# Attention and a sparse expert layer in one kernel: an earlier row table, gates on another engine, integer compares and other orders where the two meet

## The chip, the cores and the metric

The kernel runs on one core of one Trainium2 chip. The metric is the device time of one execution in microseconds. Five engines work side by side, each through its own queue of instructions in program order: TensorE (PE, with its weight loads as PEld), VectorE (DVE), ScalarE (ACT), GpSimd (POOL) and SyncE (SP). They wait for one another on semaphores. VectorE, ScalarE and GpSimd compute elementwise; GpSimd also sends and returns rows by indirect DMA, and SyncE issues most of the plain transfers.

## The reference

Input `x` is 8 sequences of 128 tokens with 128 channels, in float32. There are four stages, with a residual after the second and the fourth:

```python
h = einsum('bsd,bdh->bsh', x, W[cat]) + b[cat][:, None]          # a matrix chosen per sequence
q, k, v = heads(h @ Wq.T + bq), heads(h @ Wk.T + bk), heads(h @ Wv.T + bv)   # 16 heads of 8
scores = (q @ Wq_lsr) @ (k @ Wk_lsr).T / sqrt(32)                # causal
x = x + merge(softmax(scores) @ v) @ Wo.T + bo
du = zX * second_diff(x, along channels) + zY * second_diff(x, along tokens) + zR * x * (1 - x)
top_vals, top_idx = top_k(du @ Wg, 2); probs = softmax(top_vals)  # 2 of 8 experts per token
y_e = (silu(du @ W1[e]) * (du @ W2[e])) @ W3[e]                  # hidden width 256
x = x + sum over the 2 chosen e of probs_e * y_e
```

## The kernel before

**Attention.** A loop of 16 steps, two per sequence (`STEPS`), each with half of the heads: `scores`, row maxima on VectorE, 8 exponentials on ScalarE, transposed probabilities (`transpose_probs_half`), and `weigh_values`. TensorE's order is written by hand; so are those of the other engines.

**Routing, by units.** The sequences go on in five units, `UNIT`: three pairs, then sequence 6 alone (unit 3) and sequence 7 alone (unit 4). For each unit, in this chain: `norm_y` (VectorE) and `project_out`, or `start_residual` and `end_residual` (TensorE); `first_residual`; `channel_terms` (GpSimd), for unit 4 `last_reaction` (ScalarE) and `last_terms` (VectorE); `laplace_tokens` (TensorE); `diffuse_along` and `diffuse` (VectorE), which write `du` into `pay`; `transpose_du` and `score_experts` (TensorE, with `copy_duT` on ScalarE between); `rank_experts` (VectorE: the two best experts, as one-hot rows in `chosen_b`); `positions` (TensorE: how many tokens stand ahead in each expert's region); `find_places` (VectorE: row numbers `place_i`); and `send_tokens` (GpSimd: two indirect DMAs per sequence scatter the rows, with the token's number and gate, into `sorted_du`). `tanh_gap` on ScalarE and `carry_gates` on GpSimd compute the gates, 0.25 plus or minus a quarter of a tanh. Units 0 and 1 are routed inside the attention loop.

**Experts, by tiles.** 25 tiles of 128 rows follow: the first 8 (`FIRST`) hold rows of the first four sequences, tiles 8 to 15 (one per expert) and 16 to 24 those of the rest. Which expert a tile belongs to and where its rows start is computed on VectorE into `expert_tab` and `row_tab`. SyncE reads `row_tab` into registers (`tile_rows`, L490) and loads the tile (`load_tile`, L494); TensorE reads `expert_tab` into a register (`load_expert`, L1614). Per tile: `turn_x` transposes the rows (for groups of tiles, `SIZES`), `round_x` (ScalarE) and `rest_of_x` (VectorE) split them in a high and a low part, `expert_up` is three matmuls, `tanh_tile`, `silu` and `gate_hidden` make the hidden tile, `turn_hidden` and `copy_turned` transpose it, `expert_down` is the last matmul, `weigh_tile` applies the gate, and `return_tile` (GpSimd) scatters the result into `y_lines`. TensorE's loop at tile t runs `expert_up(t)`, `expert_down(t-2)`, `turn_hidden(t-1)`.

**The turn** is the stretch between the two: units 2, 3 and 4 are routed while tiles 0 to 2 start. SyncE's part there is:

```python
            for t in range(1, FIRST):
                load_tile(t, tile_rows(t, 1)[0])

            sp.wait_ge(rows_known, 2)                 # tabulate_second, on VectorE
            rows = tile_rows(FIRST, E)                # eight register loads
            sp.wait_ge(du_out[1], 16 * TOPK * HALF)   # all sends of units 2 to 4
            for t in range(E):
                load_tile(FIRST + t, rows[t])
```

Of the kernel before, what the change touches and what calls it, by code (L numbers as in the profile page):

```python
# [5 lines left out]
def adaln_attention_reaction_moe(  # L6
# [31 lines left out]
    I32 = mybir.dt.int32  # L38
# [45 lines left out]
    with ctx:  # L84
        def sb(name, shape, dt=F32):
            return ctx.enter_context(nc.sbuf_tensor(name, shape, dt))
# [4 lines left out]
        def sem(name):  # L91
            return ctx.enter_context(nc.semaphore(name))
# [27 lines left out]
        expert_i = sb("expert_i", [T, 4, E], I32)  # L120
        expert_f = sb("expert_f", [T, 4, E])
        before_b = sb("before_b", [T, T], BF16)
# [61 lines left out]
        top_i = sb("top_i", [T, 2, 8], U32)  # L184
        top_f = sb("top_f", [T, 2, 2])
        gap = sb("gap", [T, 2])
        gap_t = sb("gap_t", [T, 2])
        chosen_b = sb("chosen_b", [T, PAIRS, 4, E], BF16)
        place = sb("place", [T, 4, E])
# [82 lines left out]
        fill_out = sem("fill_out")  # L272
        zero_out = sem("zero_out")
        c_token = sem("c_token")
        c_token_f = sem("c_token_f")
# [63 lines left out]
        index_done = sem("index_done")  # L339
        index_f = sem("index_f")  # L340
        chosen_done = sem("chosen_done")
# [199 lines left out]
        def _(pool):  # L541
# [83 lines left out]

            def number_tokens():
                pool.iota(token_i[:, :], pattern=[[TOPK, HALF * T]], base=TOPK * HALF * T, channel_multiplier=0)\
                    .then_inc(c_token, 1)
                pool.wait_ge(c_token, 1)
                pool.tensor_copy(token_f[:, :], token_i[:, :]).then_inc(c_token_f, 1)  # L630
# [111 lines left out]
            channel_terms(3)  # L742
            carry_gates(2)
            send_tokens(2)
            carry_gates(3)
            send_tokens(3)
            carry_gates(4)
            send_tokens(4)

# [5 lines left out]
        def _(act):  # L755
# [96 lines left out]
            def tanh_gap(u):  # L852
                act.wait_ge(gap_done, u + 1)
                if u:

                    act.wait_ge(pay_gate, min(u, 3))
                nc.scalar.activation(gap_t[:, slots_of(u)], gap[:, slots_of(u)], ACT.Tanh, scale=0.5).then_inc(gap_tanh, 1)

            def round_x(g):
                act.wait_ge(x_tr, g + 1)  # L860
                if g >= 2:

                    act.wait_ge(uv_done, first_tile(g - 1))
                n = SIZES[g]
                nc.scalar.activation(duT_hi[:, g % 2, 0:n, :],  # L865
                                     turned_x_bank(g)[:, 0:T * n].rearrange("d (n s) -> d n s", n=n),
                                     ACT.Copy).then_inc(x_hi, 1)
# [54 lines left out]
            copy_duT(2)  # L922
            copy_probsT_half(STEPS - 1, 0)
            spread_inverses(B - 1)
            first_residual(3)
            copy_probsT_half(STEPS - 1, 1)
            copy_invT(4)
            tanh_gap(2)
            repeat_du(2)
            first_residual(4)  # L930
            last_reaction()
            round_x(0)
            round_x(1)
            copy_duT(3)
            repeat_du(3)
            tanh_tile(0)
            copy_duT(4)
            tanh_gap(3)
            round_x(2)
            for t in range(1, TILES + 2):  # L940
                if t == 2:
                    tanh_gap(4)
                if t == FIRST:
                    round_x(SECOND)
                if t < TILES and t != FIRST:
                    tanh_tile(t)
                if t >= 2:
                    weigh_tile(t - 2)
                if t == FIRST:
                    tanh_tile(t)  # L950
                    round_x(SECOND + 1)
                if t - 1 < TILES:
                    copy_turned(t - 1)
                if t == 1:
                    repeat_du(4)
                for g in range(3, GROUPS):
                    if g not in (SECOND, SECOND + 1) and t == turn_after(g):
                        round_x(g)
# [3 lines left out]
        def _(dve):  # L962
# [91 lines left out]
            def rank_experts(u):  # L1054
# [12 lines left out]
                for b in range(here.start, here.stop):  # L1067
                    last = nc.vector.max_index(top_i[:, b, :], top8[:, b, :], logits[:, b, :])
                last.then_inc(index_done, 1)
                dve.wait_ge(index_done, u + 1)  # L1070
                nc.vector.tensor_copy(top_f[:, here, :], top_i[:, here, 0:2]).then_inc(index_f, 1)
                dve.wait_ge(index_f, u + 1)
                nc.vector.tensor_tensor(chosen_b[:, pair_of(u), blocks(u), :], expert_f[:, 0:TOPK * n, :],
                                        top_f[:, here, :].rearrange("t b (k a) -> t (b k) a", a=1)
                                        .to_broadcast([T, TOPK * n, E]), ALU.is_equal).then_inc(chosen_done, 1)

# [193 lines left out]
            nc.vector.tensor_copy(part_f[:, :], part_i[:, :]).then_inc(cast_done, 1)  # L1270
            nc.vector.tensor_copy(expert_f[:, :, :], expert_i[:, :, :]).then_inc(cast_done, 1)
            dve.wait_ge(cast_done, 3)
            nc.vector.tensor_scalar(onehot[:, :], cat_f[:, :], part_f[:, 0:1], None, ALU.is_equal)\
# [89 lines left out]
            rank_experts(2)  # L1363
            find_places(2)
            norm_y(4)
            diffuse_along(3)
            diffuse(3)
            last_terms()
            rest_of_x(0)
            diffuse_along(4)  # L1370
            diffuse(4)
            rest_of_x(1)
            rank_experts(3)
            silu(0)
            gate_hidden(0)
            find_places(3)
            rank_experts(4)
            rest_of_x(2)
            for t in range(1, TILES):
# [7 lines left out]
                gate_hidden(t)  # L1387
                if t == 3:
                    tabulate_second()
                if t == 4:  # L1390
# [20 lines left out]
        def _(pe):  # L1411
# [370 lines left out]
            end_residual(3)  # L1782
            weigh_values(STEPS - 2)
            transpose_inverses(4)
            positions(2)
            laplace_tokens(3)
            weigh_values(STEPS - 1)
            turn_x(0)
            turn_x(1)
            start_residual(4)  # L1790
            end_residual(4)
            experts[0] = load_expert(0)
            experts[1] = load_expert(1)
            transpose_du(3)
            laplace_tokens(4)
            expert_up(0, experts[0])
            score_experts(3)
            transpose_du(4)
            pe.wait_ge(in_w3, 16)
            for t in range(1, TILES + 2):  # L1800
# [12 lines left out]
                if t == FIRST:  # L1813
                    expert_up(t, experts[t])
                    turn_x(SECOND + 1)
                if t == 1:
                    score_experts(4)
                    positions(3)
                if t - 1 < TILES:
                    turn_hidden(t - 1)  # L1820
                if t - 3 >= TILES - BACK:
                    bring_back(t - 3 - TILES + BACK)
                if t == 1:
                    turn_x(2)
                    positions(4)
                for g in range(3, GROUPS):
# [29 lines left out]
```

## Time and profile before

| | |
|---|---|
| median of 3 runs | 134.25 us (134.2 to 136.52) |
| profiled execution | 135.42 us, its span from first to last instruction 133.7 us |
| busy: TensorE, VectorE, ScalarE, GpSimd | 92%, 75%, 68%, 68% of the span |
| mean granted clock of TensorE | 0.982 of full |

The times of all rows count from the start of the span. A row's number in front of an operation is its start, the next its duration. Matmuls are pipelined, so neighbouring rows of TensorE overlap. Idle time ahead of an instruction stands in square brackets with what ended it. L numbers are lines of the kernel before.

### The profile page before, as it was taken

The numbers are of one execution on the slowest core, as the hardware profiler recorded it, in microseconds if no ns is written. First come the engines' busy times: TensorE is split into PE (matmuls) and PEld (weight loads), VectorE is DVE, ScalarE is ACT, GpSimd is POOL, SyncE is SP. The second block draws the span as 40 slices with busy tenths as digits, with TensorE's granted clock in tenths as the row PEclk, the third lists the DMA queues.
The fourth block names the chain that finished last, engine by engine and source line by source line (L and its number), as shares of the span: only waits on it lengthen the run. The fifth ranks groups of instructions, "written<-read, shape, count | busy, mean of one in ns | idle before, by whom it ended". The sixth has DMA issues, their size and how long they took to land.

```text
span 133.7 us, 3689 instructions
## 1 busy us (share of the span) xinstructions
PE 123.1 (92%) x1059; PEld 87.2 (65%) x1059; DVE 99.6 (75%) x287; ACT 91.2 (68%) x388; POOL 90.3 (68%) x163
## 2 busy tenths in 40 slices
PE   5969999899999999999999968898799999999980
PEld 5948554455665666576657846786568887887970
DVE  4955587988799998897999669566956574889542
ACT  0140889999689899989799653376648786776510
POOL 6989799999976569975791466667552664765000
PEclk9999999999999999999999999689999999999997
DMA  2658999889999900011112231111253331151152
GB/s 55 168 172 237 273 197 309 235 311 299 299 304 301 299 7 0 5 40 40 44 44 59 51 80 60 40 34 50 77 160 91 103 104 43 40 163 40 48 157 78
DMA packets 14269, 17.09 MB, mean 128 GB/s; under 512 B 2084, under 2 KB 12968, under 8 KB 14153
## 3 DMA queue, kind: packets, MB, share of 16 engines
q1 hardware_dynamic: 11321, 14.06, 35.3%
q0 software_dynamic: 1504, 2.24, 6.8%
q10 hardware_dynamic: 1424, 0.56, 1.5%
q8 instruction: 9, 0.15, 0.4%
q14 instruction: 11, 0.09, 0.3%
HBM read 13.31 MB, written 9.85 MB: 173 GB/s over the span
## 4 chain that ended last, share of the span: by engine, by line
PE 65%; DMA 10%; issue 7%; SPq 4%; DVE 4%; ACT 4%; POOL 4%; POOLq 0%; DVEq 0%; ACTq 0%
PE ps_s L1471 12%; PE ps_t L1487 11%; PE ps_m L1505 7%; PE ps_t L1659 4%; PE ps_s L1467 4%; POOL y_lines L712 4%; DMA x_nat<-in_x_dram 3%; PE ps_s L1634 3%; SPq L490 3%; PE ps_s L1638 2%; DMA y_lines<-w_nat,x_tiles 2%; PE ps_s L1635 2%; ACT probs L833 2%; DMA w_nat<-y_lines 2%; PE ps_s L1604 2%
## 5 line engine op out<-in xcount | busy, mean ns | idle before, releaser
L833 ACT ACTIVATE probs<-ps_s,neg_max 128x128 f32<-128x128 f32 x128 | 45.9, 428 | 3.1 <-DVE neg_max L965 2.9
L833 ACT ACTIVATION_READ_ACCUMULATOR probs<-ps_s,neg_max 128x1 f32 x128 | 33.5, 268 | 0.0
L712 POOL DMA_INDIRECT y_lines<-w_nat,x_tiles x21 | 20.7, 983 | 13.6 <-issue 8.1
L965 DVE TENSOR_REDUCE neg_max<-ps_s 128x4 f32<-128x512 f32 x32 | 20.8, 684 | 5.1 <-PE ps_s L1471 4.8
L705 POOL DMA_INDIRECT sorted_du<-pay,place_i x16 | 15.8, 986 | 6.9 <-issue 3.5
L1471 PE MATMUL ps_s<-k_slot,qT 32*128 32x512 f32 x64 | 18.0, 640 | 0.0
L1659 PEld LDWEIGHTS ps_t<-w_sb,hiddenT 128*128 128x128 f32 x100 | 14.1, 196 | 6.0 <-issue 4.0
L1487 PE MATMUL ps_t<-ident,probs 128*128 128x128 f32 x128 | 17.9, 279 | 0.0
L1659 PE MATMUL ps_t<-w_sb,hiddenT 128*128 (+1 forms) x100 | 17.2, 295 | 0.4 <-issue 0.4
L1197 DVE SCALAR_TENSOR_TENSOR cond_w_sb<-cond_w_sb,ps_s 128x256 f32<-128x256 f32 x25 | 10.4, 416 | 8.1 <-ACT cond_w_sb L873 8.1
L973 DVE COPY probsT<-ps_t 128x512 f32<-128x512 f32 x25 | 15.9, 666 | 0.4 <-PE ps_t L1487 0.2
L1487 PEld LDWEIGHTS ps_t<-ident,probs 128*128 128x128 f32 x128 | 13.9, 141 | 3.3 <-issue 2.7
L873 ACT ACTIVATE cond_w_sb<-ps_s 128x256 f32<-128x256 f32 x25 | 9.6, 384 | 8.9 <-PE ps_s L1638 8.6
L885 ACT ACTIVATE w_nat<-ps_t,x_tiles 128x128 f32<-128x128 f32 x24 | 8.8, 368 | 5.8 <-PE ps_t L1659 4.7
L1634 PE MATMUL ps_s<-w_hi,duT_hi 128*128 (+1 forms) x25 | 12.3, 494 | 0.4 <-ACT duT_hi L865 0.3
L1505 PEld LDWEIGHTS ps_m<-probsT,v_pad 128*32 128x32 f32 x256 | 6.1, 109 | 8.1 <-issue 7.0
L653 POOL TENSOR_TENSOR w_lo<-w_nat,w_hi 128x256 fp32r<-128x256 f32 x16 | 11.2, 730 | 0.2
L1204 DVE TENSOR_TENSOR hidden<-cond_w_sb,ps_s 128x256 f32<-128x256 f32 x25 | 10.5, 420 | 0.8
L1505 PE MATMUL ps_m<-probsT,v_pad 128*32 128x128 f32 x256 | 10.3, 278 | 0.2 <-issue 0.2
L1638 PE MATMUL ps_s<-w_hi,duT_lo 128*128 (+1 forms) x25 | 10.2, 407 | 0.0
L1635 PE MATMUL ps_s<-w_lo,duT_hi 128*128 (+1 forms) x25 | 10.1, 403 | 0.0
L1681 PE MATMUL ps_u<-ident 128*128 128x128 f32 x30 | 6.0, 366 | 1.6 <-POOL ident L544 1.6
(289 smaller groups left out, 256.5 us busy)
## 6 DMA issues: line engine op xcount, KB each, us to landing
sorted_du<-blank_rows SPq DMA_DIRECT2D x1, 5850.0 KB, 22.1
w_nat<-in_L_ffn_W_dram SPq DMA_DIRECT2D x2, 1024.0 KB, 8.8
x_tiles<-sorted_du SPq DMA_DIRECT2D x25, 65.0 KB, 1.8
w_nat<-y_lines SPq DMA_DIRECT2D x4, 256.0 KB, 2.8
x_nat<-in_x_dram SPq DMA_DIRECT2D x2, 256.0 KB, 3.8
y_lines<-x_tiles SPq DMA_DIRECT2D x1, 512.0 KB, 6.7
cond_w_sb<-in_L_cond_W_dram SPq DMA_DIRECT2D x6, 64.0 KB, 2.8
out_dram<-x_nat SPq DMA_DIRECT2D x3, 128.0 KB, 1.8
```

The lines of the kernel that those rows point to most:

```text
L705: pool.indirect_dma_start(out=sorted_du, out_offset=bass.IndirectOffsetOnAxis(ap=place_i[:, b // 2, i:i + 1], axis=0), in_=pay[:, b, k, :] ...
L712: pool.indirect_dma_start(out=y_lines, out_offset=bass.IndirectOffsetOnAxis(ap=x_tile(t)[:, D:D + 1].bitcast(I32), axis=0), in_=y_tile(t), ...
L833: last = nc.scalar.activation(probs[:, n % 3, i, :], ps_s[z][:, T * i:T * i + T], ACT.Exp, bias=neg_max[:, z, i:i + 1], accum_out=row_sum[ ...
L965: nc.vector.tensor_reduce(neg_max[:, n % 2, QC * i:QC * i + QC], s_bank(n, i).rearrange("i (c j) -> i c j", c=QC), AX, ALU.max, negate=True)\
L973: nc.vector.tensor_copy(probsT[:, n % 2, QC * i:QC * i + QC, :], ps_t[:, 512 * i:512 * i + 512].rearrange("j (c i) -> j c i", c=QC)).then_ ...
L1471: last = mm(s_bank(n, i), qT[tile, b, :], k_slot[tile, b, :, :], start=False, stop=True, skip_group_check=True)
L1487: last = nc.tensor.transpose(ps_t[:, T * c:T * c + T], probs[:, n % 3, c, :], ident[:, :])
L1505: last = mm(ps_m[32 * c:32 * c + 32, T * (b % 2):T * (b % 2) + T], v_pad[:, QC * b + c, 32 * r:32 * r + 32], probsT[:, z, QC * i + c, :], ...
L1634: mm(uv_bank(t), duT_hi[:, g % 2, j, :], w_hi, start=True, stop=False)
L1635: mm(uv_bank(t), duT_hi[:, g % 2, j, :], w_lo, start=False, stop=False)
L1638: mm(uv_bank(t), duT_lo[:, g % 2, j, :], w_hi, start=False, stop=True).then_inc(uv_done, 1)
L1659: last = mm(y_bank, hiddenT[:, t % 2, c, :], w3_sb[:, of_expert(e), c, :].rearrange("h a d -> h (a d)"), start=c == 0, stop=c == 1)
```

## The change

- **Row table early.** `tabulate_second` moves on VectorE from the end of tile 3 to just behind `find_places(2)`.
- **Last gates on ScalarE.** `carry_gates` of units 2, 3 and 4 becomes two ScalarE activations each (Identity, scale plus or minus 0.25, bias a column `quarter` that GpSimd fills early); GpSimd only sends.
- **Registers of the first experts.** `load_expert(0)` and `load_expert(1)` move from behind `end_residual(4)` to behind `weigh_values(14)` and `weigh_values(15)`.
- **Choices compared as integers.** `rank_experts` compares `top_i` with `expert_i`, both int32, and the cast to `top_f` goes, as does `expert_f`.
- **Other orders at the turn,** on TensorE, ScalarE and VectorE.

```diff
 # gpsimd, number_tokens and the main order
+                pool.memset(quarter[:, :], 0.25).then_inc(c_quarter, 1)
...
-            carry_gates(2)
-            send_tokens(2)
-            carry_gates(3)
-            send_tokens(3)
-            carry_gates(4)
-            send_tokens(4)
+            for u in range(2, 5):
+                send_tokens(u)
 # scalar
+            def carry_gates(u):
+                act.wait_ge(gap_tanh, u + 1)
+                act.wait_ge(c_quarter, 1)
+                for k, sign in enumerate((0.25, -0.25)):
+                    last = nc.scalar.activation(pay[:, batches(u), k, D + 1:D + 2],
+                                                gap_t[:, slots_of(u)].rearrange("t (b a) -> t b a", a=1),
+                                                ACT.Identity, bias=quarter[:, 0:1], scale=sign)
+                last.then_inc(pay_gate, 1)
...
             copy_probsT_half(STEPS - 1, 0)
+            copy_probsT_half(STEPS - 1, 1)
             spread_inverses(B - 1)
             first_residual(3)
-            copy_probsT_half(STEPS - 1, 1)
             copy_invT(4)
             tanh_gap(2)
+            carry_gates(2)
             repeat_du(2)
+            round_x(0)
+            round_x(1)
             first_residual(4)
             last_reaction()
-            round_x(0)
-            round_x(1)
             copy_duT(3)
+            tanh_tile(0)
             repeat_du(3)
-            tanh_tile(0)
+            tanh_gap(3)
             copy_duT(4)
-            tanh_gap(3)
-            round_x(2)
             for t in range(1, TILES + 2):
                 if t == 2:
                     tanh_gap(4)
+                    carry_gates(4)
...
+                if t == 1:
+                    round_x(2)
+                    carry_gates(3)
                 if t - 1 < TILES:
                     copy_turned(t - 1)
 # vector, rank_experts and the main order
-                nc.vector.tensor_copy(top_f[:, here, :], top_i[:, here, 0:2]).then_inc(index_f, 1)
-                dve.wait_ge(index_f, u + 1)
-                nc.vector.tensor_tensor(chosen_b[:, pair_of(u), blocks(u), :], expert_f[:, 0:TOPK * n, :],
-                                        top_f[:, here, :].rearrange("t b (k a) -> t (b k) a", a=1)
-                                        .to_broadcast([T, TOPK * n, E]), ALU.is_equal).then_inc(chosen_done, 1)
+                nc.vector.tensor_tensor(chosen_b[:, pair_of(u), blocks(u), :].rearrange("t (b k) e -> t b k e", k=TOPK),
+                                        expert_i[:, 0:TOPK * n, :].rearrange("t (b k) e -> t b k e", k=TOPK),
+                                        top_i[:, here, 0:2].bitcast(I32).rearrange("t b (k a) -> t b k a", a=1)
+                                        .to_broadcast([T, n, TOPK, E]), ALU.is_equal).then_inc(chosen_done, 1)
...
             find_places(2)
+            tabulate_second()
             norm_y(4)
             diffuse_along(3)
             diffuse(3)
+            rest_of_x(0)
+            rest_of_x(1)
             last_terms()
-            rest_of_x(0)
             diffuse_along(4)
             diffuse(4)
-            rest_of_x(1)
             rank_experts(3)
             silu(0)
             gate_hidden(0)
             find_places(3)
+            rest_of_x(2)
             rank_experts(4)
-            rest_of_x(2)
...
                 if t == 1:
                     find_places(4)
                 gate_hidden(t)
-                if t == 3:
-                    tabulate_second()
 # tensor
             weigh_values(STEPS - 2)
+            experts[0] = load_expert(0)
             transpose_inverses(4)
             positions(2)
+            weigh_values(STEPS - 1)
+            experts[1] = load_expert(1)
             laplace_tokens(3)
-            weigh_values(STEPS - 1)
             turn_x(0)
             turn_x(1)
             start_residual(4)
             end_residual(4)
-            experts[0] = load_expert(0)
-            experts[1] = load_expert(1)
             transpose_du(3)
+            expert_up(0, experts[0])
             laplace_tokens(4)
-            expert_up(0, experts[0])
             score_experts(3)
-            transpose_du(4)
             pe.wait_ge(in_w3, 16)
             for t in range(1, TILES + 2):
...
                 if t == 1:
+                    transpose_du(4)
+                    turn_x(2)
+                    positions(3)
                     score_experts(4)
-                    positions(3)
+                if t == 2:
+                    positions(4)
+                    pe.wait_ge(x_lo, 3)
+                    keep_busy(4, x_bank)
                 if t - 1 < TILES:
                     turn_hidden(t - 1)
...
-                if t == 1:
-                    turn_x(2)
-                    positions(4)
```

## Rows read from the trace of the kernel before

**Rows 1.** Windows: PE, PEld, DVE, ACT, POOL busy (instructions), granted clock, DMA, GB/s.

```profile
76.50:86.50 10.00, 8.02 (x65) 6.12 (x65) 7.43 (x38) 3.69 (x16) 7.11 (x13) 0.90 0.19 53
78.00:79.00 1.00, 0.30 (x3) 0.11 (x2) 0.36 (x2) 0.62 (x3) 0.88 (x1) 1.00 0.28 67
83.00:84.00 1.00, 0.19 (x2) 0.00 (x0) 0.90 (x9) 0.77 (x3) 0.19 (x2) 1.00 0.20 67
84.00:85.00 1.00, 0.96 (x12) 0.85 (x13) 0.73 (x3) 0.45 (x3) 0.86 (x1) 0.71 0.00 0
86.00:87.00 1.00, 1.00 (x6) 0.90 (x5) 0.08 (x1) 0.38 (x1) 0.47 (x3) 0.50 0.20 67
96.00:97.00 1.00, 0.29 (x3) 0.08 (x1) 0.96 (x5) 0.64 (x2) 0.63 (x1) 1.00 0.54 131
```

**Rows 2.** Chain of waits: start, duration, what (76 to 97 us).

```profile
76.61 0.57 PE ps_m L1505 x16
...
78.31 1.01 issue
...
84.43 0.28 PE ps_m L1576 x7
...
84.88 0.73 PE ps_s L1634
...
86.46 0.85 PE ps_t L1659 x4
...
87.74 0.56 PE ps_s L1604 x4
...
90.43 0.08 DVE row_tab L1139
...
90.52 0.27 SPq L490
...
95.08 1.80 DMA x_tiles<-sorted_du
```

**Rows 3.** Timeline of TensorE, 84 to 100 us.

```profile
84.04 0.39 PE L1572 MATMUL ps_m<-base_f,ones_f 1*128 1x16 f32 x2 [0.85 <-DVE chosen_b L1073]
...
95.83 0.38 PE L1650 MATMUL ps_s<-ident,hidden 128*128 128x128 f32 x2
96.92 0.33 PE L1604 MATMUL ps_s<-ident,x_tiles 128*128 128x128 f32 x1 [0.71 <-DMA x_tiles<-sorted_du]
...
99.33 0.50 PE L1634 MATMUL ps_s<-w_hi,duT_hi 128*128 128x512 f32 x1 [0.31 <-ACT duT_hi L865]
```

**Rows 4.** SyncE's queue waits: us in total, times, longest.

```profile
SPq L490 <- DVE row_tab L1139: 11.9, 1, 11.9
```

**Rows 5.** Register loads of TensorE's queue, 76 to 80 and 82.4 to 86 us: ns.

```profile
L1614 PEldq TENSOR_LOAD <-expert_tab x2: 317/404/491, 77.6 to 78.5; - x2
...
L1614 PEldq TENSOR_LOAD <-expert_tab x1: 298/298/298, 84.4 to 84.4; - x1
```

**Rows 6.** GpSimd's timeline at the last two sends, and landing of all sends.

```profile
87.31 0.99 POOL L705 DMA_INDIRECT sorted_du<-pay,place_i  x1 [0.81 <-POOL pay L693]
88.61 0.97 POOL L705 DMA_INDIRECT sorted_du<-pay,place_i  x1 [0.30 <-issue]
...
DMA to landing us min/median/max: 2.3/2.3/3.1
```

**Rows 7.** Timeline of VectorE: unit 3's cast and compare, the second hidden tile.

```profile
81.32 0.17 DVE L1071 CAST top_f<-top_i 128x2 f32<-128x2 uint32 x1
81.52 0.18 DVE L1073 TENSOR_TENSOR chosen_b<-expert_f,top_f 128x16 bf16<-128x16 f32 x1
...
85.53 0.41 DVE L1204 TENSOR_TENSOR hidden<-cond_w_sb,ps_s 128x256 f32<-128x256 f32 x1
```

**Rows 8.** Timeline of ScalarE: a tanh on one column, a hidden tile's copy.

```profile
84.24 0.21 ACT L857 ACTIVATE gap_t<-gap 128x1 f32<-128x1 f32 x1
...
96.30 0.38 ACT L880 ACTIVATE hiddenT<-ps_s 128x256 f32<-128x256 f32 x1
```

More of the change, by code:

```diff
@@ L120, in adaln_attention_reaction_moe @@
         expert_i = sb("expert_i", [T, 4, E], I32)
-        expert_f = sb("expert_f", [T, 4, E])
         before_b = sb("before_b", [T, T], BF16)
@@ L184, in adaln_attention_reaction_moe @@
         top_i = sb("top_i", [T, 2, 8], U32)
-        top_f = sb("top_f", [T, 2, 2])
         gap = sb("gap", [T, 2])
         gap_t = sb("gap_t", [T, 2])
+        quarter = sb("quarter", [T, 1])
         chosen_b = sb("chosen_b", [T, PAIRS, 4, E], BF16)
@@ L273, in adaln_attention_reaction_moe @@
         zero_out = sem("zero_out")
+        c_quarter = sem("c_quarter")
         c_token = sem("c_token")
@@ L339, in adaln_attention_reaction_moe @@
         index_done = sem("index_done")
-        index_f = sem("index_f")
         chosen_done = sem("chosen_done")
@@ L1270, in _ @@
             nc.vector.tensor_copy(part_f[:, :], part_i[:, :]).then_inc(cast_done, 1)
-            nc.vector.tensor_copy(expert_f[:, :, :], expert_i[:, :, :]).then_inc(cast_done, 1)
-            dve.wait_ge(cast_done, 3)
+            dve.wait_ge(cast_done, 2)
             nc.vector.tensor_scalar(onehot[:, :], cat_f[:, :], part_f[:, 0:1], None, ALU.is_equal)\
```

## The prediction

> **What bounds the kernel now.** The page's strip of engines shows TensorE over 90% busy almost everywhere, so I looked for the stretches where it isn't, or where it works slowly. Windows of one microsecond give the place: in 78 to 79 us it is busy 0.30, in 83 to 84 us 0.19, in 96 to 97 us 0.29; and in 84 to 88 us it looks fully busy, but at a granted clock of 0.71, then 0.50, the lower of its two levels, 1.2 GHz [rows 1]. That is the turn from attention to the experts (77 to 90 us) and the step from the first eight tiles to the second eight (96 us). The diff touches little else.
>
> The chain of waits then says what ends last in each. At 78.31 it has 1.01 us "issue": the two register loads of `load_expert(0)` and `(1)`, with nothing in flight behind them. From 84.88 to 88.30 it runs through TensorE at half clock: `expert_up(2)`, `expert_down(0)`, `turn_hidden(1)`, `turn_x(3)`. From 90.52 it lies on SyncE: the eight register loads of the second row table, 4.56 us up to the first tile transfer at 95.08, and the transfer, 1.80 us [rows 2]. SyncE had waited 11.9 us for that table, which VectorE wrote at 90.43 in one short instruction, though its input `front` is complete before `rank_experts(2)` in VectorE's order [rows 2, 4]. TensorE paid 0.71 us at 96.92 for it, and 0.31 us at 99.33 [rows 3]. After that TensorE sets the pace of the tiles up to the last return, so what the tile loop gains at its start I carry to the end in full.
>
> **The change part by part.** I count in the time of the profiled run.
>
> Row table early. `tabulate_second` moves to just after `find_places(2)`, about 77 us; SyncE is free from 78.6 us (90.5 less the 11.9 of the wait [rows 4]), so its eight register loads run from 78.6 to 83.2, under its wait for the second half's sends. Tile 8 is then released by the sends. The last of these starts at 88.61 now, an estimate of 88.0 after the change (next part); with 2.3 us to land (3.1 at most) and 1.80 us to load, tile 8 stands in SBUF at 92.2 to 93.0 [rows 2, 6]. TensorE asks for it at about 96.1 now, or 94.5 once the turn is shorter: 1.5 us to spare or more, so the wait is gone. What is late next: `turn_hidden(6)` ended at 96.21, ScalarE copied it until 96.68, and `expert_down(6)`, which follows `turn_x(4)` in TensorE's order, needs that copy [rows 3, 8]. It comes behind `turn_x(4)`, 96.92 and 0.33, so at about 97.2 now, and can't come before 96.75. So of the 0.71 us only 0.45 comes back; the following `expert_up(8)`, tanh, `round_x(5)` chain keeps its own length. **Term: -0.45** (-0.3 to -0.8, the larger if the 0.31 at 99.33 goes as well). VectorE pays 0.15 us ahead of `norm_y(4)`, hidden while it would wait for the values of the last step.
>
> Gates on ScalarE, for units 2 to 4. GpSimd loses two instructions a unit, and with them the restart: a send began 0.81 us after the last gate, where one behind another send follows after 0.30 [rows 6]. With some 0.35 us for the two gates themselves that is up to 0.9 us a unit. Unit 4's sends will however wait for `place_i`, which comes no earlier than now (below), so the end of the sends moves by 0.6, not by 2.5; and since tile 8 has slack, none of it reaches the end. ScalarE pays six small ACTIVATEs; the trace has no Identity with a tile as its bias on one column, the nearest row is the tanh on one column at 0.21 us [rows 8], so 0.2 to 0.3 each. Behind the first pair stand `repeat_du(2)` and `round_x(0)`, behind the second `copy_turned(0)`, behind the third `tanh_tile(2)`. Six of them are 1.2 to 1.8 us, and ScalarE was busy 3.7 of the 10 us from 76.5 to 86.5 [rows 1]; that covers them. Term 0; bounds 0 and +0.3, one gate that lands ahead of a step on the chain.
>
> Integer compare. One CAST and its step disappear from each `rank_experts`: 81.32 to 81.52, 0.2 us [rows 7]. The compare reads int32 where it read float; no row shows that form, the nearest is the float one at 0.18. It stands on the chain to `positions` for units 3 and 4; I count 0.2 for each there, in the orders at the turn, and between 0 and 0.3 as the bounds.
>
> Register loads. The load itself takes 0.30 to 0.49 us; with what the queue does around it, two take 77.6 to 79.32, 0.85 each. One starts at 84.4 while the matmuls issued ahead of it run until 86.46, and costs nothing there [rows 2, 5]. So the queue runs ahead, by at least the 12 matmuls of `positions(4)` and `expert_up(2)` and their weight loads, some 22 instructions, that were then outstanding. `weigh_values` is 16 matmuls with 16 weight loads in 0.57 us [rows 2], 0.018 each. A load behind it is hidden if the queue holds all of it; with 22 in hand it has 0.4 us of cover and shows up to 0.45. Bounds for both loads: 0 to +0.9; I take 0.25, nearer to hidden, because the row at 84.4 is one of full cover. The Trainium skill, TensorE: Matmul & The Clock Gate, Part 1 on the array and its queue depths, gives TensorE a queue of 64 instructions; by that both would be fully hidden and the sum 0.25 us better. The row at 84.4 agrees so far as it goes: 22 and no stall.
>
> The orders at the turn. The 1.01 us at 78.31 goes: `transpose_du(3)` and `expert_up(0)` start near 78.4 instead of 79.32 [rows 2]. But unit 4's chain doesn't start there. It runs through `end_residual(4)`, which stays at about 78.3 (its `norm_y(4)` waits for `weigh_values(15)` as before), ScalarE's residual and reaction, then `last_terms` and `diffuse(4)` on VectorE; it gains 0.2 us, as `rest_of_x(0)` no longer stands between. Without the CAST `positions(3)` comes 0.6 to 0.7 us earlier and unit 4's choice, 84.0 now, 0.5 earlier. Then the new order takes that back: `positions(4)` stands behind `expert_up(2)`, whose last matmul waits for `rest_of_x(2)` (about 82.9), one register load and `expert_down(0)`, so it starts at about 84.35, against 84.04 now [rows 3]. `find_places(4)` stands ahead of `gate_hidden(1)` on VectorE as before, so the second hidden tile, ready at 85.94 now [rows 7], is ready at about 86.1. TensorE needs it for `turn_hidden(1)`. In the trace that came at 87.31 only, because TensorE was still busy at half clock [rows 2]; after the change `expert_up(2)` and `expert_down(0)` lie ahead of `positions(4)` and are over by 84.4, and four `keep_busy` transposes (as much work as `turn_x(3)`, some 0.4 us) lie in the wait for the hidden tile; without that wait they would cost their 0.4. So at full clock `turn_hidden(1)` runs at 86.15 and `turn_x(3)` ends at 86.75 instead of 88.30: -1.55. Less 0.25 for the register loads: **term -1.3**.
>
> **The sum.** -0.45 - 1.3 = -1.75. The profiled run took 135.42 us (span 133.7 and 1.7 around it) and becomes 133.7. The median of the runs shown is 134.25, 1.2 below the profiled run. Taking the gain over as it stands: **132.5 us**.
>
> **The rivals.** First, the gain at the turn is no gain in the median run. `expert_up(2)`, `expert_down(0)`, `turn_hidden(1)` and `turn_x(3)` take the 3.42 us from 84.88 to 88.30 at half clock [rows 2]; at full clock that would be 1.7 us, and the old order, too, would have ended at about 86.6, as early as I get for the new one. For it speaks that the profiled run is 1.2 us above the median, close to the 1.5 that the half clock costs. If usual runs keep their clock, only the 0.45 remains, less 0.25 for the register loads: 134.0.
>
> Second, slower: TensorE falls to half clock in the changed kernel too. Before it fell, within 84 to 85 us, it had stood 0.85 us waiting for unit 4's choice and 1.01 us at 78.31 [rows 1 to 3]; the new order has waits of some 0.3, 0.75 and 0.65 us (for `rest_of_x(2)`, behind the register load, for the hidden tile), nearly as many in sum. Its place is 82 to 87 us, its price about 1.5 us, and it decides if these waits, spread as they are, still bring the clock down. If a usual run keeps its clock now, that gives 134.0 + 1.5 = 135.5. Against it: no single wait of the new order is as long as those two, and the `keep_busy` transposes stand in the last.
>
> Third, more: the register loads are wholly hidden, the 0.31 us at 99.33 goes too, and unit 4's positions aren't held up behind `expert_down(0)` (0.3 us, if its register load is hidden as at 84.4). Then 132.5 - 0.25 - 0.45 - 0.3 = 131.5; with the CAST saved in the two units of the attention loop too, 131.3.
>
> That the change doesn't do what it says would need the second half's tiles still to come late: unit 4's `place_i` would have to be over 1.5 us later than I have it. I give that 3 in 100, inside the first rival (its time would be 134.25).
>
> **How the numbers follow.** Forecast 132.5: 0.45. First rival 134.0: 0.30. Second, 135.5: 0.12. Third, 131.3 to 131.5: 0.13. The range leaves out the second rival and a little of the third: 131.2 to 134.7. A measurement here tells some 2% from no change, 131.6 to 136.9. Faster by more than that is most of the third rival, 0.12; slower would take two stretches at half clock, 0.04; within it 0.84.
>
> **What would show it.** Right: SyncE's eight register loads before 84 us; the first of tiles 8 to 15 landed by 93; no wait for `x_tiles` at `turn_x(4)`; no "issue" of 1 us ahead of `transpose_du(3)`; `turn_x(3)` over by 87, at clock 1.00 throughout. Wrong: a gap of 0.5 us or more behind `weigh_values(14)` and `(15)`; a window at 0.50 between 80 and 90; `gate_hidden(1)` later than 86.5; SyncE's wait for the second half's sends ending after 94.

## The result, and the profile after

The changed kernel takes **133.44 us** (median of 20 runs, 132.91 to 135.13). The kernel before, with the three runs shown first and 17 more beside the changed one, takes 135.66 us (20 runs, 133.69 to 145.69), more than the 134.25 of the three alone. The ratio is **0.9916, 95% interval 0.9886 to 0.9945**: faster by some 0.8%, below the 2% named in the prediction. It leaves out runs well above the fastest of their kernel. 133.44 lies inside the predicted range, 0.9 above the 132.5.

How the runs fall matters more than their median. Every run has a mean granted clock over its whole span. In the 77 runs of the kernel before that stood beside the experiments, 32 had a clock of 0.99 or more and took 133.93 us on average; 45 had less, mostly 0.975 to 0.985, and all but one disturbed run took 135.73 on average. Of the 20 runs of the changed kernel 18 had 0.99 or more, at 133.36; two had 0.987 and took 134.47 and 135.13. So the kernel before takes one of two times, 1.8 us apart, and the changed one nearly always the faster of its own. **At 0.99 or more on both sides the change is worth 0.57 us.**

The profiled run of the changed kernel took 133.49 us (span 131.7, before 133.7), at clock 1.000. The same windows as in [rows 1], the last one moved to where tile 8 is now turned:

```profile
76.50:86.50 10.00, 9.03 (x75) 6.67 (x65) 7.68 (x38) 5.82 (x24) 6.84 (x8) 1.00 0.21 59
78.00:79.00 1.00, 1.00 (x5) 0.80 (x6) 0.60 (x4) 0.96 (x4) 0.70 (x1) 1.00 0.30 70
83.00:84.00 1.00, 0.76 (x6) 0.61 (x5) 0.50 (x2) 0.81 (x4) 0.86 (x1) 1.00 0.20 67
84.00:85.00 1.00, 1.00 (x14) 0.91 (x15) 0.25 (x2) 0.37 (x1) 0.83 (x1) 1.00 0.20 67
86.00:87.00 1.00, 1.00 (x8) 0.92 (x8) 0.52 (x2) 0.65 (x2) 0.69 (x2) 1.00 0.00 0
94.00:95.00 1.00, 0.57 (x6) 0.33 (x4) 0.97 (x4) 0.78 (x4) 0.87 (x1) 1.00 0.76 192
```

TensorE is busy 9.03 of the ten microseconds instead of 8.02, and the clock stays at 1.00, the level of 2.4 GHz. TensorE's timeline, as in [rows 3]:

```profile
74.36 0.64 PE L1512 MATMUL ps_m<-probsT,v_pad 128*32 128x128 f32 x16
75.36 0.30 PE L1526 MATMUL ps_s<-ident,inv_rep 128*128 128x128 f32 x1 [0.35 <-ACT inv_rep L782]
...
77.91 0.33 PE L1561 MATMUL ps_u<-ident,pay 128*128 128x128 f32 x1
...
83.27 0.71 PE L1666 MATMUL ps_t<-w_sb,hiddenT 128*128 x4 [0.24 <-issue]
...
84.64 0.66 PE L1688 MATMUL ps_s<-ident 128*128 128x128 f32 x4
85.83 0.44 PE L1657 MATMUL ps_t<-ident,hidden 128*128 128x128 f32 x2 [0.53 <-DVE hidden L1213]
86.10 0.60 PE L1611 MATMUL ps_s<-ident,x_tiles 128*128 128x128 f32 x4
...
94.30 0.27 PE L1611 MATMUL ps_s<-ident,x_tiles 128*128 128x128 f32 x1
95.06 0.71 PE L1666 MATMUL ps_t<-w_sb,hiddenT 128*128 x4 [0.49 <-ACT hiddenT L886]
...
97.21 0.50 PE L1641 MATMUL ps_s<-w_hi,duT_hi 128*128 128x512 f32 x1 [0.31 <-ACT duT_hi L871]
```

The 1.01 us ahead of `transpose_du(3)` (77.91) is gone, `turn_x(3)` is over at 86.70, and `turn_x(4)` (94.30) waits for nothing. In place of that wait `expert_down(6)` waits 0.49 us for ScalarE's copy; the 0.31 at the end stays. The kernel before has `weigh_values(14)` here:

```profile
74.86 0.64 PE L1505 MATMUL ps_m<-probsT,v_pad 128*32 128x128 f32 x16
```

It starts at 74.86 before and at 74.36 now. That half microsecond is no gain of the change: in the four runs of the old orders profiled below it starts at 74.39 to 74.56. Counted from there, `turn_x(3)` ends after 12.34 us instead of 13.44, and `expert_up(9)` starts after 22.85 instead of 24.47. So between the two profiled runs, 1.93 us apart, 0.50 is start-up, 1.1 the turn and 0.5 the step to tile 8; some 0.2 is lost again further on.

SyncE's wait for the sends (it replaces the wait of [rows 4]), its register loads from 75 us on, and its eight transfers with their landing:

```profile
SPq L493 <- DMA sorted_du<-pay,place_i: 8.3, 2, 8.1
```

```profile
L489 SPq TENSOR_LOAD <-row_tab x10: 262/268/332, 75.9 to 82.0; - x10
```

```profile
L493 SPq DMA_DIRECT2D x_tiles<-sorted_du x8: 332/333/333, 90.7 to 94.3; - x8
...
DMA to landing us min/median/max: 1.9/1.9/1.9
```

The last loads are over by 82.5, the sends release SyncE at 90.7, and the first tile lands at 92.6, 1.7 us before TensorE wants it. TensorE's own two register loads (as in [rows 5]), the last two sends on GpSimd (as in [rows 6]), unit 4's compare and the second hidden tile on VectorE (as in [rows 7]), and a pair of gates on ScalarE, which had no row before:

```profile
L1621 PEldq TENSOR_LOAD <-expert_tab x2: 314/402/491, 74.4 to 76.2; - x2
```

```profile
85.72 0.96 POOL L705 DMA_INDIRECT sorted_du<-pay,place_i  x1 [0.60 <-DVE place_i L1098]
86.99 0.96 POOL L705 DMA_INDIRECT sorted_du<-pay,place_i  x1 [0.30 <-issue]
```

```profile
83.01 0.17 DVE L1081 TENSOR_TENSOR chosen_b<-expert_i,top_i 128x16 bf16<-128x16 int32 x1
...
85.36 0.41 DVE L1213 TENSOR_TENSOR hidden<-cond_w_sb,ps_s 128x256 f32<-128x256 f32 x1
```

```profile
83.09 0.48 ACT L860 ACTIVATE pay<-gap_t,quarter 128x1 f32<-128x1 f32 x2
```

### The profile page after: what moved, and what is told of

The parts are those of the page before. It is cut to its first block, busy times and chain, and to the rows that moved or that the text cites. A ratio compares the mean times of both kernels' runs of the same rounds, so it can differ in the third digit from the quotient of the medians.

```text
span 131.7 us, 3695 instructions
## 1 busy us (share of the span) xinstructions
PE 122.6 (93%) x1063; PEld 86.5 (66%) x1063; DVE 98.9 (75%) x281; ACT 92.3 (70%) x394; POOL 89.1 (68%) x158
## 4 chain that ended last, share of the span: by engine, by line
PE 59%; POOL 12%; DMA 11%; DVE 7%; issue 7%; ACT 2%; POOLq 0%; DVEq 0%; ACTq 0%; SPq 0%
PE ps_t L1494 12%; PE ps_s L1478 10%; PE ps_m L1512 7%; PE ps_t L1666 6%; DMA coef_rows<-in_condB_zR_dram 6%; POOL y_lines L712 4%; PE ps_s L1641 3%; PE ps_s L1474 3%; PE ps_s L1645 3%; PE ps_s L1642 3%; DMA w_nat<-y_lines 2%; DMA y_lines<-w_nat,x_tiles 2%; PE ps_s L1657 1%; POOL cols_in L551 1%; PE ps_t L1657 1%
## 5 line engine op out<-in xcount | busy, mean ns | idle before, releaser
L829 ACT ACTIVATION_READ_ACCUMULATOR probs<-ps_s,neg_max 128x1 f32 x128 | 31.7, 248 | 0.0
L1666 PEld LDWEIGHTS ps_t<-w_sb,hiddenT 128*128 128x128 f32 x100 | 13.5, 190 | 6.7 <-issue 5.0
L1666 PE MATMUL ps_t<-w_sb,hiddenT 128*128 (+1 forms) x100 | 16.7, 290 | 0.9 <-ACT hiddenT L886 0.5
L653 POOL TENSOR_TENSOR w_lo<-w_nat,w_hi 128x256 fp32r<-128x256 f32 x16 | 11.2, 729 | 0.2
```

Of the source, the lines that this page charges most:

```text
L829: last = nc.scalar.activation(probs[:, n % 3, i, :], ps_s[z][:, T * i:T * i + T], ACT.Exp, bias=neg_max[:, z, i:i + 1], accum_out=row_sum[ ...
L1666: last = mm(y_bank, hiddenT[:, t % 2, c, :], w3_sb[:, of_expert(e), c, :].rearrange("h a d -> h (a d)"), start=c == 0, stop=c == 1)
```

## The experiments

The question: how much of the 2 us is work that was saved, and how much is a clock that no longer falls? "Clock kept" below means runs with a mean clock of 0.99 or more; a profiled one at 0.993 has its turn at 1.00 and loses the rest at the end of the span.

**The early row table alone,** in the kernel before.

```diff
             find_places(2)
+            tabulate_second()
             norm_y(4)
...
-                if t == 3:
-                    tabulate_second()
```

> The kernel before with one edit: the second row table is written behind find_places(2). Theory (three separate gains): only the step at tile 8 gains, 0.45 us, ratio about 0.997 (0.994 to 1.000); the granted clock of its runs varies as that of the kernel before. Rival (the table is the whole change): the ratio of the change itself, 0.992, -1.1 us. In the profile either way: eight register loads of SyncE before 84 us, no wait for x_tiles at turn_x(4).

Measured: 135.57 us (5 runs). One kept its clock and took 133.36; the other four took 134.55 to 139.03. The profiled one, of 134.55, has no wait for `x_tiles` at tile 8, but its clock falls at the turn:

```profile
84.00:85.00 1.00, 1.00 (x13) 0.86 (x13) 0.73 (x5) 0.15 (x2) 0.70 (x2) 1.00 0.00 0
85.00:86.00 1.00, 1.00 (x6) 0.92 (x6) 0.68 (x4) 0.38 (x1) 0.97 (x2) 0.68 0.20 67
86.00:87.00 1.00, 1.00 (x7) 1.00 (x6) 0.74 (x2) 0.64 (x2) 0.22 (x2) 0.50 0.20 67
```

The table takes away its own wait and nothing of the clock. Five runs are too few for its size.

**Old orders, with work in the two waits.** The kernel before, with 15 transposes of the identity that nobody reads, in the waits of 1.01 and 0.85 us.

```diff
             end_residual(4)
+            keep_busy(8, ps_t[:, 640:768])
             experts[0] = load_expert(0)
...
                     turn_x(2)
+                    keep_busy(7, ps_t[:, 640:768])
                     positions(4)
```

> The kernel before with 15 more identity transposes on TensorE in its two idle stretches of the turn (8 behind end_residual(4), 7 ahead of positions(4)); nothing else changes. Theory (what the new orders gain at the turn is mostly that TensorE does not fall to half clock): mean clock 0.995 or more in nearly all runs, no window at 0.50 in the profile, 0.993 to 0.997 of before, and a smaller spread. Rival (the orders shorten the path whatever the clock): the clock may rise, the time stays within 0.3%, or rises by the up to 0.5 us that badly placed transposes cost.

Measured: 133.53 us (11 runs, 133.33 to 133.81), ratio 0.9938 (0.9896 to 0.998), clock kept in all 11. TensorE's timeline at the turn and at tile 8:

```profile
82.57 0.93 PE L1681 MATMUL ps_t<-ident 128*128 128x128 f32 x7
83.59 0.39 PE L1572 MATMUL ps_m<-base_f,ones_f 1*128 1x16 f32 x2
...
85.78 0.60 PE L1604 MATMUL ps_s<-ident,x_tiles 128*128 128x128 f32 x4
...
95.20 0.33 PE L1604 MATMUL ps_s<-ident,x_tiles 128*128 128x128 f32 x1 [1.05 <-DMA x_tiles<-sorted_du]
```

This answers most of the question. Nothing is moved and nothing saved, `positions(4)` starts 9.2 us behind `weigh_values(14)` as before, and the median falls by 2 us. With `weigh_values(14)` at 74.39, `turn_x(3)` ends after 11.99 us: **at full clock the old orders, with filler, are 0.35 us faster up to there than the new ones.** The first rival's 86.6 is 11.7 us by the same count.

**The same with the early table** (both diffs above).

> The kernel before with two edits: the 15 transposes of e2_old_busy and the early row table; old orders, gates on GpSimd, the cast and the register loads where they were. Theory (clock and table are all that the change gains, its orders cost 0.35 us at full clock: weigh_values(14) to the end of turn_x(3) took 12.34 us in the changed kernel and 11.99 in e2_old_busy): 132.8 to 133.1 us, 0.3 to 0.6 below the changed kernel, ratio to before 0.987 to 0.991, clock 0.99 or more in nearly all runs. Rival (the new orders, gates or compare carry part of the gain): 133.4 or more.

Measured: 133.06 us (11 runs, 132.88 to 133.4), ratio 0.9886 (0.9839 to 0.9933), clock kept in all. `weigh_values(14)` starts at 74.40 and `turn_x(3)` ends at 86.50, after 12.10:

```profile
85.90 0.60 PE L1603 MATMUL ps_s<-ident,x_tiles 128*128 128x128 f32 x4
```

The table is worth 0.47 by the medians. Two edits and filler do as well as the whole change, or 0.3 better.

**The changed kernel without its four transposes.**

```diff
                     positions(4)
-                    pe.wait_ge(x_lo, 3)
-                    keep_busy(4, x_bank)
```

> The changed kernel without the four keep_busy transposes. Theory that they hold the clock: some runs show a mean clock of 0.987 or less and cost 1 to 1.6 us more, median 0.3 to 1.0 us above the changed kernel, ratio to before 0.994 to 1.000. Rival (the shorter waits of the new orders are enough, the transposes lie in a wait): the time of the changed kernel, ratio 0.992, clocks 0.99 to 1.00.

Measured: 134.57 us (11 runs), ratio 0.9992 (0.9936 to 1.0049). Four runs kept their clock, at 133.57; seven did not, at 134.70. The wait for the second hidden tile is 1.11 us where 0.53 was left beside the transposes:

```profile
85.97 0.44 PE L1657 MATMUL ps_t<-ident,hidden 128*128 128x128 f32 x2 [1.11 <-DVE hidden L1213]
```

The transposes take nothing off the path. Without them the ratio shows no gain, but kind by kind this kernel is still faster than the one before: by 0.36 us where the clock is kept (133.57 against 133.93), by 1.0 us where it is not (134.70 against 135.73).

**The changed kernel with the table late again.**

```diff
             find_places(2)
-            tabulate_second()
...
+                if t == 3:
+                    tabulate_second()
```

> The changed kernel with the second row table back behind the third tile. Theory: 0.45 us come back, ratio 0.995, and the spread stays as small as that of the changed kernel, since the turn is untouched. Rival (the table is the whole change): ratio 1.000. In the profile turn_x(4) waits 0.5 to 0.7 us for x_tiles again.

Measured: 134.56 us (11 runs), ratio 1.0008 (0.9963 to 1.0053); 134.44 over the eight with clock kept, so the table is worth some 1.1 us in the new orders. The profiled run is the slowest of the eight, 134.98:

```profile
96.16 0.33 PE L1612 MATMUL ps_s<-ident,x_tiles 128*128 128x128 f32 x1 [1.42 <-DMA x_tiles<-sorted_du]
```

The wait was 0.71 in the profile before and 1.05 in old orders with filler. TensorE asks for tile 8 some 5.7 to 5.9 us behind the start of the cast to `row_tab` in all three; SyncE's side varies. Here the cast itself took 0.47 us and one register load 0.40:

```profile
89.04 0.47 DVE L1148 CAST row_tab<-front 1x8 int32<-1x8 f32 x1
```

In the profile before they took 0.15 and at most 0.27. Why the cast was slow was not tried, and whether the other seven runs had it too is not known.

**The changed kernel with both register loads behind `end_residual(4)` again.**

```diff
-            experts[0] = load_expert(0)
...
-            experts[1] = load_expert(1)
...
             end_residual(4)
+            experts[0] = load_expert(0)
+            experts[1] = load_expert(1)
             transpose_du(3)
```

> The changed kernel with both register loads of the first experts back behind end_residual(4). Theory (they are hidden where the change put them): 1.0 us without work behind end_residual(4) again, everything of TensorE behind it later, the end of turn_x(3) 0.3 to 0.9 us later, 133.7 to 134.3, and the clock falls in more runs. Rival (unit 4's chain on ScalarE and VectorE covers them): within 0.2 us of the changed kernel, 133.4.

Measured: 133.72 us (11 runs), ratio 0.9968 (0.9928 to 1.0008), ten with clock kept, at 133.69: the loads' new place is worth 0.3 us. `weigh_values(14)` starts at 74.49 here:

```profile
75.22 0.33 PE L1526 MATMUL ps_s<-ident,inv_rep 128*128 128x128 f32 x1
...
78.71 0.30 PE L1561 MATMUL ps_u<-ident,pay 128*128 128x128 f32 x1 [0.91 <-DVE pay L1060]
```

The inverses start 0.73 us behind `weigh_values(14)`, in the changed kernel 1.00: the first load is not free in its new place, 0.27 us of it show. In the kernel before the inverses start 0.57 us behind `weigh_values(14)` (75.43). The other 0.16 us come from ScalarE's new order, which writes `inv_rep` only after both copies of the probabilities: by the chain of waits `inv_rep` ends 0.04 us ahead of the inverses here.

**The changed kernel with the gates of units 2 to 4 on GpSimd again.**

```diff
-                send_tokens(u)
+                carry_gates(u)                   # GpSimd, the calls on ScalarE go
+                send_tokens(u)
```

> The changed kernel with the gates of units 2 to 4 back on GpSimd. Theory (the end of the sends has slack): the sends end 1 to 1.6 us later, tile 8 lands 1.0 to 1.7 us later and the time stays within 0.2 us of the changed kernel, 133.4, ratio 0.992. Rival (the sends are the limit of tile 8): 0.5 to 1 us slower, 133.9 to 134.4, with a wait for x_tiles at turn_x(4).

Measured: 133.6 us (11 runs), ratio 0.9955 (0.9906 to 1.0004), nine with clock kept, at 133.48: 0.1 us over the changed kernel, less than can be told. The sends come 1.5 us later and stay inside the slack of tile 8:

```profile
87.21 0.99 POOL L705 DMA_INDIRECT sorted_du<-pay,place_i  x1 [0.81 <-POOL pay L693]
88.50 0.96 POOL L705 DMA_INDIRECT sorted_du<-pay,place_i  x1 [0.30 <-issue]
```

The profiled run is one of the two that lost their clock, so TensorE reached tile 8 late in it, and the slack is judged by the nine others. It shows something else. From `weigh_values(14)` to the second hidden tile TensorE's order is that of the changed kernel, and its waits are the same to 0.01 us, yet here the clock falls:

```profile
85.86 0.69 PE L1655 MATMUL ps_t<-ident,hidden 128*128 128x128 f32 x2 [0.53 <-DVE hidden L1211]
```

```profile
86.00:87.00 1.00, 1.00 (x6) 1.00 (x7) 0.55 (x2) 0.38 (x1) 0.37 (x3) 0.50 0.20 67
```

**The changed kernel with the cast and the float compare again** (operands shortened here; VectorE also casts `expert_f` once at the start).

```diff
+                nc.vector.tensor_copy(top_f[:, here, :], top_i[:, here, 0:2]).then_inc(index_f, 1)
+                dve.wait_ge(index_f, u + 1)
                 nc.vector.tensor_tensor(chosen_b[...], 
-                                        expert_i, top_i, ALU.is_equal)
+                                        expert_f, top_f, ALU.is_equal)
```

> The changed kernel with the choices cast to float and compared as floats again. Theory (a CAST and its step of 0.2 us a unit, which show only in units 3 and 4 as far as the unit's choice stands on TensorE's way): positions(3) up to 0.2 us later, positions(4) 0.0 to 0.2 us later, the second hidden tile with it; 133.4 to 133.7. Rival (the int32 compare itself is slow and eats what the CAST saved): 133.3 to 133.4, no change.

Measured: 134.0 us (10 runs), ratio 0.9953 (0.9898 to 1.0007); seven with clock kept, 133.39 to 135.16, at 133.95 in the middle. That is over both expectations. The rival (an int32 compare that eats the saving) is out: the compare took 0.17 us above, as the float one did. The profile shows the 0.2 us that was expected, a wait of 0.36 at `positions(3)` where the changed kernel has 0.16:

```profile
81.39 0.39 PE L1584 MATMUL ps_u<-base_f,ones_f 1*128 1x16 f32 x2 [0.36 <-DVE chosen_b L1086]
```

The other 0.3 or so I can't place. `weigh_values(14)` starts at 74.65 here, 0.29 later than in the changed kernel, but it starts at up to 74.64 in the other profiles of the new orders, so that is not shown to be the cast. From 84 us on this profile runs at half clock, though no wait of TensorE from `weigh_values(14)` to there is longer than that 0.36:

```profile
84.00:85.00 1.00, 1.00 (x6) 0.78 (x5) 0.27 (x1) 0.58 (x3) 0.69 (x2) 0.54 0.20 67
```

**VectorE's order turned round.** The second hidden tile is late because `find_places(4)` stands ahead of `gate_hidden(1)` and waits for `positions(4)`. In the changed kernel, without the transposes:

```diff
-                if t == 1:
-                    find_places(4)
                 gate_hidden(t)
+                if t == 1:
+                    find_places(4)
...
-                    pe.wait_ge(x_lo, 3)
-                    keep_busy(4, x_bank)
```

> The changed kernel with gate_hidden(1) ahead of find_places(4) on VectorE and without the four keep_busy transposes. Theory (the wait of TensorE for the second hidden tile is made by that order): turn_hidden(1) starts right behind positions(4), 1.0 us earlier than in the changed kernel, 132.3 to 132.6 us; as the wait is gone, the clock stays up in most runs without the transposes. Rival: the later place_i of unit 4 delays the sends and tile 8, which had 1.7 us to spare in the changed kernel, and turn_x(4) waits: gain under 0.5 us, 132.9 or more; or the clock falls as in e3_no_busy, 134.5.

Measured: **132.17 us** (5 runs, 132.09 to 132.42), ratio 0.9846 (0.9771 to 0.9921). VectorE's hidden tile and its next step, then TensorE:

```profile
83.64 0.42 DVE L1213 TENSOR_TENSOR hidden<-cond_w_sb,ps_s 128x256 f32<-128x256 f32 x1
84.84 0.21 DVE L1090 TENSOR_REDUCE count<-ps_m 1x8 f32<-1x64 f32 x1 [0.78 <-PE ps_m L1596]
```

```profile
84.61 0.19 PE L1596 MATMUL ps_m<-chosen_b,ones_b 128*1 128x64 bf16 x1
84.74 0.44 PE L1657 MATMUL ps_t<-ident,hidden 128*128 128x128 f32 x2
85.01 0.60 PE L1611 MATMUL ps_s<-ident,x_tiles 128*128 128x128 f32 x4
```

The hidden tile is ready at 84.06 instead of 85.77, `turn_hidden(1)` follows `positions(4)` without a wait, and `turn_x(3)` ends after 11.16 us (`weigh_values(14)` at 74.45). Again, for the interval:

> The changed kernel with gate_hidden(1) ahead of find_places(4) on VectorE and without the four keep_busy transposes, the same kernel as e8_gate_first, for its interval. Theory (the wait for the second hidden tile was made by VectorE's order; with it gone TensorE has no long wait left at the turn, so the clock stays at 1.00 in every run): 132.0 to 132.4 in all runs, ratio 0.975 to 0.985. Rival (the five runs of before happened to keep their clock): some runs at a mean clock below 0.99, 133.5 or more, and a median of 132.4 or more.

Measured: 132.14 us (6 runs, 132.08 to 132.67), ratio **0.9808 (0.9749 to 0.9867)**. All eleven runs of the two kept their clock, with no filler in the order. Against the run without transposes (133.57 with clock kept) the one swap on VectorE is worth 1.3 us.

**The same swap in the old orders,** with the early table.

```diff
             find_places(2)
+            tabulate_second()
...
-                if t == 1:
-                    find_places(4)
                 gate_hidden(t)
+                if t == 1:
+                    find_places(4)
...
-                if t == 3:
-                    tabulate_second()
```

> The kernel before with two edits only: the early row table, and gate_hidden(1) ahead of find_places(4). Theory (in the old orders TensorE's waits are the 1.01 us for the register loads and the 0.85 us for unit 4's choice; the second hidden tile is no wait there, so the order on VectorE gives nothing): full-clock runs at 132.9 to 133.2 as with the fifteen transposes and the early table, and the clock falls in about half of the runs as before, those at 134.4 to 134.9; median anywhere between. Rival (VectorE's order alone gives the 1.2 us, whatever TensorE's order): full-clock runs at 132.0 to 132.4.

Measured: 134.14 us (12 runs), ratio 0.9954 (0.9901 to 1.0006). Six kept their clock, at 133.36 (133.17 to 133.67); six did not, at 135.04. The rival is out. Nor is there a sign of a gain of the swap in the old orders: the one run of the early table alone that kept its clock took 133.36 too. My 132.9 to 133.2 was a little low. The wait for unit 4's choice is still there, as is the 1.01 us ahead of it:

```profile
83.67 0.60 PE L1571 MATMUL ps_m<-base_f,ones_f 1*128 1x16 f32 x2 [0.92 <-DVE chosen_b L1073]
```

So the best version needs both: TensorE's new order and register loads, which take away these two waits, and the swap on VectorE, which takes away the one that they leave.

## Why the prediction missed, step by step

**The step that failed is the carrying over of the turn's term: "Taking the gain over as it stands: 132.5".** The sum was worked out in a run in which the clock falls, and then taken from 134.25, the time of a run that keeps it (133.6 to 134.5 in the 32 such runs). For those runs the term of -1.3 was mis-sized: there the turn gives nothing, or costs up to 0.5 us. With the table late in both kernels it costs 0.5 (134.44 against 133.93). Against the old orders with filler and table it costs 0.3 (133.36 against 133.09; 12.34 us up to the end of `turn_x(3)` against 12.10). Against the six clock-kept runs of the old orders with the table and the swap it costs nothing (133.36 both). In the runs in which the clock falls, 45 of 77, the turn gives some 1.8: 135.73 less 133.36, less 0.5 to 0.7 for the table.

Against the profiled run the sum came out near, 133.7 worked out and 133.49 measured, in part by luck: 0.50 of the difference is start-up, and the turn measured 1.1 where 1.3 stood.

I had most of this as the first rival, at 0.30, with the right argument ("the old order, too, would have ended at about 86.6") and the row for it, a profiled run 1.2 us above the median. But its condition, that usual runs keep their clock, did not hold either: the median of the 77 is 135.45. What both missed is that the kernel before takes one of two times, and that three runs don't tell which is the usual one.

- **The row table: mechanism right, size too small in the new orders.** The 0.49 us behind ScalarE's copy came as worked out, so did the eight loads before 84 us, the landing before 93 and the slack of 1.5 us or more (1.7). The term of -0.45 measured 0.47 in the old orders and some 1.1 in the new. So the clock-kept runs gain 0.57, 1.1 for the table less 0.5 for all the rest, where the first rival had 0.45 less 0.25.
- **Register loads: +0.25 was near.** The first shows 0.27 us; the second starts at 76.2 behind `weigh_values(15)` at 76.14, and the next matmuls follow 0.69 us after its start, 0.58 with the loads elsewhere: 0.1 more. The load at 74.4 began with `weigh_values(14)` at 74.36, so its 32 instructions were all queued ahead of it. That agrees with the queue of 64 of the Trainium skill, TensorE: Matmul & The Clock Gate, Part 1. What did not follow is my "fully hidden": a load with its register operations takes some 0.85 us, and `weigh_values` is 0.57 us of work. ScalarE's new order costs another 0.16 at the same place, which the sum left out.
- **Gates on ScalarE: 0 held,** 0.48 a pair where I had 0.4 to 0.6, and 0.1 us if undone.
- **Integer compare:** the int32 form takes the 0.17 us of the float one, so the 0.2 of the cast is saved; at `positions(3)` it shows as such.
- **The hidden tile** came at 85.77 (86.1 worked out; counted from `weigh_values(14)` 11.4 and 11.2) and was the last to arrive, as worked out. I took `find_places(4)` ahead of it as given and asked only what the wait costs, not who makes it: the swap, 1.3 us, was worth more than any term of my sum measured at full clock.
- **The second rival** (half clock in the changed kernel too) comes true in 2 of 20 runs, at 1.1 and 1.8 us more where I had 1.5, and without the transposes in 7 of 11. I had named them as what stands against it. **The third** needed the 0.31 us at tile 9 to go, which stayed, and loads wholly hidden, which they are not.

Open: what makes the clock fall in one run and not in the next. Open too: the clock-kept runs of the kernel before take 133.93, with filler 133.53, though the filler saves no work. None of them was profiled.

## What to carry to other kernels

Before you take a gain off a median, ask whether the profiled run is one of those that make the median: a run with a window at half clock and a time well above the median is another case, and a gain that lies in that window belongs to it alone. Three runs don't show how often each case comes; look at the clock of each run. Cost each order at full clock for both kernels first, then the clock by itself, by putting work that nobody reads into the old order's waits. And where a wait is left that the new order was built around, look at who makes it: here one swap on another engine did more than the filler.

## What the runs showed of the hardware

**The clock of TensorE can differ from run to run of one kernel, and with the same waits.** The kernel before lost it in 45 of 77 runs and then took 1.8 us more; in its profiled run it fell behind waits of 1.01 and 0.85 us some 5 us apart [rows 2, 3]. Runs that lost it, by what TensorE did at the turn:

- waits of the old orders filled with transposes: 0 of 22;
- four transposes, no wait there over 0.53 us where profiled: 2 of 20 in the changed kernel, 3 of 11 with the late table, 2 of 11 with gates on GpSimd, 3 of 10 with the cast;
- the same with a wait of 0.91 us behind the old place of the register loads: 1 of 11;
- no transposes, one wait of 1.11 us: 7 of 11;
- the two waits of the old orders with the early table: 4 of 5, with the swap too 6 of 12;
- no transposes, no wait over 0.35 us: 0 of 11.

Waits that are short or filled go with a kept clock, and transposes of the identity that nothing reads hold it. Where the clock fell is known only for the profiled runs, at the turn in all five. But the longest wait doesn't decide a single run: with gates on GpSimd the clock fell behind the very waits with which the changed kernel kept it, and with the cast behind none over 0.36 us.

**A cast of one row of eight** took 0.15 to 0.20 us on VectorE in twelve profiles and 0.47 in one, for the same instruction.
